# A four-layer graph network on one core: two small-row product groups written over 128 rows, and the last graph's attention scores issued two heads at a time

**Profile.** The page is one execution under the profiler, slowest core; times in us unless marked ns, Lnnn a source line. Parts: engine busy times, 40 slices in busy tenths (PEclk is TensorE's granted clock), DMA queues, the critical chain, the costliest instruction groups (busy, mean ns, idle before and its releaser), DMA issues.

```text
span 1602.0 us, 28213 instructions
## 1 busy us (share of the span) xinstructions
PE 1476.8 (92%) x10426; PEld 1117.6 (70%) x10426; DVE 1192.0 (74%) x2667; ACT 886.4 (55%) x1501; POOL 285.6 (18%) x348
## 2 busy tenths in 40 slices
PE   5778799999999999999999999999999999999985
PEld 4677677768777677777767777776777777677733
DVE  6465877978778777777878777787777778787673
ACT  3334455564565656556565655656465565656564
POOL 3211021213012030211203021130311103030001
PEclk9789999999999999999999999999999999999998
DMA  7010112002210302121020212102121211021021
GB/s 228 1 53 14 61 47 80 27 27 73 66 60 14 109 30 65 59 79 59 13 95 32 76 59 79 59 13 74 50 79 59 66 72 52 27 85 41 14 68 38
DMA packets 58554, 92.21 MB, mean 58 GB/s; under 512 B 4289, under 2 KB 23297, under 8 KB 58497
## 3 DMA queue, kind: packets, MB, share of 16 engines
q1 hardware_dynamic: 58496, 91.44, 17.4%
HBM read 83.04 MB, written 8.39 MB: 57 GB/s over the span
## 4 chain that ended last, share of the span: by engine, by line
PE 65%; issue 16%; DVE 10%; ACT 5%; POOL 2%; DMA 1%; ACTq 0%; POOLq 0%; SPq 0%; DVEq 0%
PE ring_f L1360 41%; PE ring_b L1360 9%; PE ring_b L1640 6%; PE pv_acc L1656 6%; PE ring_f L1537 2%; POOL rstd L501 2%; ACT hf L580 1%; DVE att L1191 1%; DVE m L992 1%; ACT uz L570 1%; DVE bns L951 1%; DVE tr_l L992 1%; DVE uz L992 1%; PE ring_f L1437 1%; DVE rows L1119 1%
## 5 line engine op out<-in xcount | busy, mean ns | idle before, releaser
L1191 DVE TENSOR_TENSOR att<-ring_b,at 128x1024 f32<-128x1024 f32 x256 | 308.2, 1219 | 93.5 <-PE ring_b L1640 89.0
L728 ACT ACTIVATE att<-att 128x1024 f32<-128x1024 f32 x256 | 268.3, 1055 | 163.8 <-DVE att L1191 162.5
L501 POOL TENSOR_TENSOR rstd<-var,mhalf 128x4 f32<-128x4 f32 x80 | 81.7, 1021 | 735.4 <-DVE var L966 735.3
L1360 PE MATMUL ring_f<-w,uz 128*128 128x256 f32 (+1 forms) x896 | 197.0, 342 | 2.4 <-DVE uz L992 1.8
L1360 PE MATMUL ring_f<-m,tr_h 128*128 128x256 f32 x1024 | 190.8, 287 | 0.0
L1360 PEld LDWEIGHTS ring_f<-w,uz 128*128 128x128 f32 x896 | 150.7, 191 | 34.7 <-DVE uz L992 7.5
L1360 PEld LDWEIGHTS ring_f<-m,tr_h 128*128 128x128 f32 x1024 | 158.6, 191 | 22.8 <-issue 22.0
L1360 PEld LDWEIGHTS ring_f<-m,inc_n 128*128 128x128 f32 x1024 | 129.2, 197 | 37.0 <-issue 26.6
L1360 PE MATMUL ring_f<-m,inc_n 128*128 128x256 f32 x1024 | 136.3, 291 | 16.3 <-POOL m L505 16.2
L1360 PE MATMUL ring_f<-m,tr_l 128*128 128x256 f32 x512 | 144.5, 282 | 0.0
L1656 PE MATMUL pv_acc<-att,xp_n 128*32 128x512 f32 x1024 | 134.9, 604 | 4.6 <-ACT att L728 3.5
(11 more groups left out here) (178 smaller groups left out, 2787.1 us busy)
## 6 DMA issues: line engine op xcount, KB each, us to landing
at<-in_adjT SPq DMA_DIRECT2D x32, 1024.0 KB, 6.8
rows<-in_adjT SPq DMA_DIRECT2D x16, 1024.0 KB, 6.1
adj_n<-in_adj SPq DMA_DIRECT2D x16, 1024.0 KB, 5.2
x_in<-in_x SPq DMA_DIRECT2D x16, 512.0 KB, 3.9
out_x<-h SPq DMA_DIRECT2D x16, 512.0 KB, 6.9
wrow<-in_adj SPq DMA_DIRECT2D x16, 256.0 KB, 5.5
att<-in_Wk SPq DMA_DIRECT2D x3, 256.0 KB, 5.5
att<-in_W1T SPq DMA_DIRECT2D x1, 512.0 KB, 9.3
```

The source lines that it names most:

```text
L501: pool.tensor_tensor(rstd[k][:], var[k][:], mhalf[:], ALU.pow).then_inc(rstd_made[k].sem, 1)
L728: act.activation(v, v, ACT.Tanh).then_inc(tanh_made.sem, 1)
L1191: dve.tensor_tensor(att[:, u % 2, 2 * half:2 * half + 2], ring_b[half][:], at[:, u % NT].unsqueeze(1).broadcast_to([P, 2, N]), ALU.mult).t ...
L1360: ins = pe.matmul(dst, lhsT, rhs, start=(first and n == 0), stop=(last and n == len(pairs) - 1), skip_group_check=True)
```

**Starting point.**

- time, median of 3: 1603.48 us (1602.44 to 1604.51)
- profiled execution: 1603.98 us, span 1602.0 us
- PE / DVE / ACT / POOL busy: 92% / 74% / 55% / 18%
- chain that ended last: PE 65%, issue 16%, DVE 10%, ACT 5%
- granted TensorE clock, mean: 0.983 of full
- 6-row products (rowz, stat_t): 64, median 379 ns each
- score products (L1640): 1536, median 392 ns each

**Task.**

```python
# L0: H = (adj != 0); Dn, Be are inverse degrees
h = relu(hypergraph_conv(x, adj, W1, b1))       # 512 -> 512 channels
h = layer_norm(h, gamma, beta)                   # over the 512 channels
y = hypergraph_conv(h, adj, W2, b2)              # xw = h @ W2.T, then Dn*(H @ (Be*(H.T @ xw)))
# L2: per head
attn = tanh(A[:, None] * einsum('bhnj,bhmj->bhnm', Xc, Xp))
out  = relu(einsum('bhnm,bhmk->bhnk', attn, Xp))
```

**Modification.** The six-row product is written over all 128 rows of `stat_t` and `rowz`; both are set to zero once in the set-up, so that rows 6 to 127 add nothing. In the last graph alone, a unit's twelve score products come as six for heads 0 and 1, then six for heads 2 and 3; each six waits only for VectorE's read of the PSUM tile that it writes. All other graphs keep the old order.

```diff
--- before.py
+++ after.py
@@ -340,7 +340,7 @@
         set_act = sem("set_act")
         set_pool = sem("set_pool")
         W1_LOADS, PARAM_LOADS, MORE_LOADS = 3, 11, 6
-        SET_W1, SET_COLUMNS, SET_W2, SET_DONE = 1, 12, 24, 42
+        SET_W1, SET_COLUMNS, SET_W2, SET_DONE = 1, 12, 26, 44
 
         stage, stage2 = att[:].rearrange("p a h n -> p (a h n)"), hb[:].rearrange("p t d -> p (t d)")
         staged = lambda a: a.rearrange("p (t n) -> p t n", t=2)
@@ -900,7 +900,9 @@
 
             def set_up_w2():
                 step(dve.memset(sel[:].bitcast(F32), 0.0))
-                step(dve.memset(rowb[:].bitcast(F32), 0.0), now=True)
+                step(dve.memset(rowb[:].bitcast(F32), 0.0))
+                step(dve.memset(stat_t[:].bitcast(F32), 0.0))
+                step(dve.memset(rowz[:].bitcast(F32), 0.0), now=True)
                 step(dve.memset(sel[0:1].bitcast(F32), 1.0))
                 step(dve.memset(sel[32:33].bitcast(F32), 1.0))
                 dve.wait_ge(set_pe, 1)
@@ -1440,7 +1442,7 @@
             def xw(q, ks):
                 zh, zl = (a[:].rearrange("p a n -> p (a n)") for a in (uz, m2))
                 for i in (2 * q, 2 * q + 1):
-                    pairs = [(stat_t[0:6, i * P:(i + 1) * P], rowz[0:6])] if ks[-1] == HT_ - 1 else []
+                    pairs = [(stat_t[:, i * P:(i + 1) * P], rowz[:])] if ks[-1] == HT_ - 1 else []
                     for k in ks:
                         v = slice(k * N + i * P, k * N + (i + 1) * P)
                         pairs += three(zh[:, v], zl[:, v], w2[:, 0, k], w2[:, 1, k])
@@ -1632,15 +1634,18 @@
                             pe.wait_ge(ax_lo.sem, ax_lo.after(g, 2, ago=1))
                         if seen(g, 1):
                             pe.wait_ge(o_made.sem, o_made.after(g, 2, ago=1))
-                else:
+                elif not ends(g):
                     pe.wait_ge(gated.sem, gated.after(g, 2 * u))
-                for n, (p, c) in enumerate(((0, 0), (0, 1), (1, 0))):
-                    for h in range(4):
-                        head = slice(h * KH, (h + 1) * KH)
-                        ins = pe.matmul(ring_b[h // 2][:, h % 2], xp_s[head, p, part, t * P:(t + 1) * P],
-                                        xc_t[head, c, part], start=(n == 0), stop=(n == 2), skip_group_check=True)
-                        if n == 2 and h % 2 == 1:
-                            ins.then_inc(scored.sem, 1)
+                for heads in (((0, 1), (2, 3)) if ends(g) else ((0, 1, 2, 3),)):
+                    if ends(g) and u > 0:
+                        pe.wait_ge(gated.sem, gated.after(g, 2 * u - 1 + heads[0] // 2))
+                    for n, (p, c) in enumerate(((0, 0), (0, 1), (1, 0))):
+                        for h in heads:
+                            head = slice(h * KH, (h + 1) * KH)
+                            ins = pe.matmul(ring_b[h // 2][:, h % 2], xp_s[head, p, part, t * P:(t + 1) * P],
+                                            xc_t[head, c, part], start=(n == 0), stop=(n == 2), skip_group_check=True)
+                            if n == 2 and h % 2 == 1:
+                                ins.then_inc(scored.sem, 1)
 
             def k_attend(g, u):
                 part, t = divmod(u, NT)
```

**Forecast.** The prediction took TensorE to bound the kernel around the products with W2. From 1603.5 us it took off 19 for the small products, added 0.5 for the halved scores and 0.4 for the memsets: about 1585 us, range 1579 to 1592 us.

**After the run.** The kernel now needs 1.2% less time.

The changed kernel takes 1584.11 us (median of 4 runs, 1582.48 to 1586.44) against 1603.34 us of the kernel before beside it: a ratio of 0.9877, 95% interval 0.9866 to 0.9889, 19.2 us less. The profiled execution of the changed kernel has a span of 1584.4 us.

What follows compares the result with a forecast made beforehand.

Steps and rivals of the forecast that it cites:

- The chain of waits runs along TensorE through nearly all of a repeated turn: Around the products with W2: TensorE bounds the kernel, busy for 92% of the span, with the chain of waits along it.
- 64 small products lose 0.34 to 0.39 us each, one passage staying where scores come ahead; 1.15 to 1.45 us a graph: Each 6-row product loses this passing from few rows to all and back; over 128 rows, 18 to 23 us return in all.
- The passage that was to stay behind the scores: At the group's first product, where 32-row scores come just ahead, one change of row count was expected to remain.
- A few tenths of it become a wait ahead of the next convolution, so 1.2 us a graph: Before the next convolution, which needs a VectorE result: of some 1.3 us a graph, 1.2 us arrive, 19 us in all.
- The last graph's halved scores lose 0.5 us in all, because two heads at a time use fewer rows; VectorE starts 0.2 us sooner: Last graph's scores: VectorE some 0.2 us sooner, perhaps 0.2 to 0.4 us more TensorE time a unit; 0.5 us lost over eight units.
- The two memsets cost 0.4 us once: Near the start of the kernel, the two added memsets cost about 0.4 us, once.
- The way to the other side that was named: At the small products: 0.35 us belongs to starting an accumulation, nothing returns, 1606 us; chance of slower 0.02.

**Why the prediction was right.**

**The main cause.** TensorE, which bounds the kernel around the products with W2, lost time each time it passed between a product over few rows and its neighbours over 128 rows, 0.34 to 0.39 us there and back. Written over 128 rows, the product of mean and bias costs 0.12 us like the others: the distance from one to the next fell from 0.82 to 0.87 us to 0.47. With this part of the change alone the kernel took 1584.76 us against 1603.91, ratio 0.9876, the same as with both parts (1584.11 us, ratio 0.9877). Two runs show that it is the passage and not the small product itself. With six rows kept and the small products merely placed side by side in pairs, which removes two of a graph's three returns to six rows, the stretch that holds them became 0.77 us shorter a graph, where the full change brings 1.27, and the kernel took 1594.52 us, 9.4 us less; a second small product beside the first added only 0.12 us. With 64 rows in place of 128 the distance stayed at 0.86 us and the gain was gone (1607.69 us). So it is not the number of empty rows that counts, but that the shape differs from that of the neighbours. Other row counts were not measured, and no row shows what TensorE does during the passage.

The Trainium skill, page "TensorEngine Tiling (Array Packing)", section Key Properties, says that changing the tiling mode, not just the tile, drains TensorE; its section Available Configurations lists row tilings of 32, 64 and 128. The traces agree: 6 and 64 rows among 128-row products both pay, and 64 rows behind 32-row scores add a tenth of a microsecond that six rows behind them did not pay. Here the way there and back costs the 0.34 to 0.39 us above.

**The sum, step by step.**

- *The chain of waits runs along TensorE through nearly all of a repeated turn.* Not quite as it was read. Of a turn's 94.1 us, 22.93 stand in that chain at GpSimd, marked issue, between two of its `rstd` operations, and that is where the products with W2 are. TensorE's own busy time shows that it bounds this stretch: 21.73 of the 22.93 us, then 20.46 of 21.66 in the changed kernel.
- *64 small products lose 0.34 to 0.39 us each, one passage staying where scores come ahead; 1.15 to 1.45 us a graph.* Right. In a repeated turn the sixteen products (four small, twelve large) went from 3.41 us, up to the attention products at 1364.41, to 2.08 us, up to those at 1347.29: 1.33 us less. They start here, in the kernel before, then in the changed one:

```profile
1361.00 0.35 PE L1360 MATMUL ring_f<-rowz,stat_t 6*128 6x256 f32 x1
```

```profile
1345.21 0.38 PE L1362 MATMUL ring_f<-rowz,stat_t 128*128 128x256 f32 x1
```

  The passage that was to stay behind the scores is there too: the first step of the group takes 0.57 us, the others 0.47 to 0.48.
- *A few tenths of it become a wait ahead of the next convolution, so 1.2 us a graph.* The amount was close, but the reason did not occur in the repeated turns. In the changed kernel's timeline of that turn,

```profile
1347.29 1.06 PE L1661 MATMUL pv_acc<-att,xp_n 128*32 128x512 f32 x8
1347.33 0.88 DVE L999 SCALAR_TENSOR_TENSOR m<-ring_f,rstd,m 128x256 fp32r<-128x256 f32 x2 [0.79 <-ACT m L575]
...
1348.29 3.97 PE L1362 MATMUL ring_f<-m,inc_n 128*128 128x256 f32 x31
```

  VectorE's result is there at 1348.21 us and the convolution starts at 1348.29, right behind the attention products, without a recorded wait. VectorE and ScalarE start earlier with the earlier products, and the slack, from that result to the convolution's start, fell from 0.86 to 0.08 us. 1.27 us a turn arrive. A saving much larger at this place would have met that wait. In the first graph, where no other graph's products stand behind, all of it became a wait: the convolution starts 4.22 us after the first small product in both kernels (47.96 to 52.18, and 49.74 to 53.96 us), in the changed one behind a recorded 2.11 us of waiting for VectorE. Fifteen graphs at 1.27 us make about 19 us; that sixteen at 1.2 make the same is luck.
- *The last graph's halved scores lose 0.5 us in all, because two heads at a time use fewer rows; VectorE starts 0.2 us sooner.* Wrong in the reasons, harmless in size. With this part alone the kernel took 1604.74 us against 1603.91, ratio 1.0002 (0.9992 to 1.0012), which cannot tell half a microsecond from nothing; from the last graph's first scores to its last VectorE product it is 26.55 us against 26.50. Where nothing holds the second six, they do not come behind the first: the twelve products start in three groups of four in either order, the first four between 1526.575 and 1526.598 us in the changed kernel, between 1544.714 and 1544.724 before. So the twelve still take 0.98 us, and VectorE starts 1.10 us after the first of them where it was 1.11. What the split does gain is given back by the next unit. In the kernel before, VectorE's products of unit 1 (timeline of VectorE):

```profile
1549.32 2.36 DVE L1191 TENSOR_TENSOR att<-ring_b,at 128x1024 f32<-128x1024 f32 x2 [1.14 <-PE ring_b L1640]
```

  In the changed kernel (timelines of TensorE, then VectorE)

```profile
1526.58 0.98 PE L1645 MATMUL ring_b<-xc_t,xp_s 32*128 32x512 f32 x12 [1.56 <-DVE xc_t L994]
1527.54 1.95 PE L1362 MATMUL ring_f<-at,h 128*128 128x512 f32 x4
1529.42 1.62 PE L1645 MATMUL ring_b<-xc_t,xp_s 32*128 32x512 f32 x12
1530.97 1.98 PE L1362 MATMUL ring_f<-at,h 128*128 128x512 f32 x4
1532.89 1.06 PE L1661 MATMUL pv_acc<-att,xp_n 128*32 128x512 f32 x8
1533.88 0.99 PE L1645 MATMUL ring_b<-xc_t,xp_s 32*128 32x512 f32 x12
```

```profile
1530.49 2.36 DVE L1193 TENSOR_TENSOR att<-ring_b,at 128x1024 f32<-128x1024 f32 x2 [0.46 <-PE ring_b L1645]
1534.96 2.36 DVE L1193 TENSOR_TENSOR att<-ring_b,at 128x1024 f32<-128x1024 f32 x2 [2.11 <-PE ring_b L1645]
```

  unit 1's scores begin before VectorE is done with unit 0, and VectorE waits 0.46 us for them instead of 1.14. But the six of the second tile start only when that tile is free, at 1530.09, so the unit's scores hold TensorE for 1.55 us (1529.42 to 1530.97) where they held it for 0.90. That takes the place of 0.60 us in which TensorE stood idle ahead of this unit before. The products of layer 3 and of attention stand in order behind, and VectorE waits 2.11 us for unit 2 instead of 1.44. From unit 0's scores to unit 2's it is 7.30 us, and it was 7.33.
- *The two memsets cost 0.4 us once.* Right: the first idle time of TensorE that they lengthen went from 2.65 to 3.08 us.

**The way to the other side that was named**, that the cost belongs to the start of an accumulation, fell twice. The product adds to a sum begun earlier, so nothing starts there; and at the same place, in the same order and into the same bank, the 128-row product follows its neighbours at 0.12 us.

**What to carry to other kernels.**

In a run of products over all rows, look at the distance from one start to the next around any product over fewer rows; a small product is cheap only among products of its own row shape. Fill such a product with zero rows up to its neighbours' shape, once, if the buffers are there; where they aren't, put the small ones side by side, which brought back 0.77 of 1.27 us a graph here. Before a wait is shortened, see what the engine that it holds does next: here 0.60 us of idle time became 0.65 us more under the scores.

**What the runs showed of the hardware that was not expected.**

64 rows among 128-row products cost as much as six (0.86 us a step), so half-filling brings nothing.

Six 32-row products (two heads) alone were no faster than twelve (four heads). Where the second six were held back, the first six started two by two, at 1529.42, 1529.76 and 1529.99 us, and VectorE followed 1.07 us after the first. Where nothing held the second six, the twelve started four by four, as in the old order, and took 0.98 us, with VectorE 1.10 us after the first: the second two heads ran beside the first two.

Parts of the span outside the change vary with TensorE's clock. The last graph ends with sixteen products of layer 3 with the adjacency (`at` and `h`). Ahead of them TensorE is idle for 5.75 us in both kernels, and the granted clock is 0.50, the lower of the two levels (1.2 GHz), in a stretch of 2 us near their start; in the next 2 us it is 0.92 in the kernel before and 0.67 in the changed one, and the sixteen products take 8.78 and 9.33 us. The windows of the changed kernel (us, then busy time by engine, granted clock, DMA share, GB/s):

```profile
1566.00:1568.00 2.00, 2.00 (x4) 0.87 (x3) 0.10 (x1) 0.00 (x0) 0.00 (x0) 0.50 0.00 0
1568.00:1570.00 2.00, 2.00 (x4) 0.75 (x3) 0.00 (x0) 0.00 (x0) 0.00 (x0) 0.67 0.00 0
```

Behind the same 5.75 us of idle time the same products took 8.79 us with the 128 rows alone, 8.83 with the new order of the scores alone, 10.16 with the small products in pairs and 10.12 with 64 rows, so the half microsecond is not put down to the change. Another such stretch lies near 344 us: eighteen products took 4.61 us in the changed kernel and 3.06 before (granted clock 0.63 and 1.00), behind the same idle times in both. Why the clock was lower in the one and not in the other, no row shows. The products with W2 of the first graph also started 1.78 us later in the changed kernel, of which the memsets explain 0.43; the granted clock from 40 to 50 us was 0.66 there and 0.83 before. From the first graph's products to the last graph's, fifteen graphs, the profiled executions differ by 18.87 us, 1.26 a graph. This leaves out the two ends, but it holds stretches at the lower clock too; from 360 to 1570 us the granted clock is 1.00 in both kernels, so the 1.27 us of the repeated turns is the change alone.

The Trainium skill, page "TensorE: Matmul & The Clock Gate", section "Why this matters for your kernels", says that a gap without TensorE work brings the clock back to its lower level; the 5.75 us of idle time and the 0.50 behind it agree. The stretch near 344 us came behind gaps of 0.16, 0.16 and 1.07 us.
